# A second interleaving of two half-pipelines in the middle stages, with pads zeroed first and two row presets issued later

**Trace summary.** One profiled execution on the slowest core, in us unless ns is written; L12 is line 12 of the kernel. 1 busy time (PEld: TensorE's weight loads), 2 busy tenths in 40 slices (PEclk: granted clock), 3 DMA queues, 4 the chain that ended last, 5 costly groups with the idle time before them and its releaser, 6 DMA issues. The chain is left out here.

```text
span 1469.0 us, 30179 instructions
## 1 busy us (share of the span) xinstructions
PE 1091.3 (74%) x12753; PEld 708.1 (48%) x12753; DVE 830.8 (57%) x2013; ACT 561.5 (38%) x1035; POOL 223.0 (15%) x280
## 2 busy tenths in 40 slices
PE   4566747976975887986697798666778589998880
PEld 2125324556433436542455643445334378778780
DVE  2571265772196685158577218533354446589786
ACT  2212315223424533433523352331324255655550
POOL 4000010000040000013000004000120413446434
PEclk7686757987997898899799799666998799999995
DMA  3500002000000200000200000420001202323322
GB/s 75 143 2 5 1 15 61 30 2 4 15 1 14 62 30 4 17 1 6 69 17 16 4 15 1 107 88 1 14 15 43 98 33 62 116 69 96 98 80 57
DMA packets 64238, 58.27 MB, mean 40 GB/s; under 512 B 16368, under 2 KB 52008, under 8 KB 64040
## 3 DMA queue, kind: packets, MB, share of 16 engines
q1 hardware_dynamic: 60008, 47.96, 11.2%
q0 software_dynamic: 4096, 8.40, 1.9%
HBM read 28.84 MB, written 21.63 MB: 34 GB/s over the span
## 5 line engine op out<-in xcount | busy, mean ns | idle before, releaser
L487 POOL TENSOR_TENSOR dzsum<-dzsum,front 128x512 f32<-128x512 f32 x32 | 50.4, 1574 | 555.9 <-DVE front L1022 555.9
L2212 PE MATMUL PS<-middle,late_host 128*32 128x512 f32 x960 | 107.6, 601 | 21.7 <-DMA middle<-v_pad 17.9
L2844 PE MATMUL PS<-middle,hT 128*128 128x128 f32 x736 | 100.9, 281 | 8.9 <-DVE middle L1386 8.1
L1982 ACT ACTIVATE hT<-PS,middle 128x128 f32<-128x128 f32 x368 | 104.8, 378 | 2.7 <-PE PS L2832 1.4
L2832 PE MATMUL PS<-xt,middle 128*128 128x128 f32 x736 | 102.1, 284 | 1.0 <-issue 0.9
L2844 PEld LDWEIGHTS PS<-middle,hT 128*128 128x128 f32 x736 | 92.8, 196 | 17.5 <-issue 9.9
L2832 PEld LDWEIGHTS PS<-xt,middle 128*128 128x128 f32 x736 | 94.4, 201 | 1.9 <-issue 1.8
L551 POOL DMA_INDIRECT middle<-os_d,idx x64 | 66.3, 1037 | 107.8 <-DMA os_d<-middle 87.9
L2157 PE MATMUL PS<-middle 32*32 32x64 f32 (+1 forms) x3072 | 46.3, 216 | 41.9 <-issue 41.8
L2212 PEld LDWEIGHTS PS<-middle,late_host 128*32 128x32 f32 x960 | 31.3, 110 | 87.8 <-issue 82.8
L2157 PEld LDWEIGHTS PS<-middle 32*32 32x32 f32 x3072 | 42.8, 112 | 46.4 <-issue 46.0
(11 more groups left out here) (468 smaller groups left out, 2545.0 us busy)
## 6 DMA issues: line engine op xcount, KB each, us to landing
middle<-v_pad SPq DMA_DIRECT2D x64, 135.0 KB, 3.1
xs_d<-_attn_hidden_states_dram SPq DMA_DIRECT2D x2, 1472.0 KB, 9.4
middle<-xs_d SPq DMA_DIRECT2D x4, 576.0 KB, 5.0
os_d<-middle SPq DMA_DIRECT2D x4, 576.0 KB, 3.4
x_tc<-_attn_hidden_states_dram SPq DMA_DIRECT2D x4, 512.0 KB, 4.1
x_d<-front SPq DMA_DIRECT2D x4, 512.0 KB, 2.6
x2T_d<-xe SPq DMA_DIRECT2D x4, 512.0 KB, 3.1
swaT_d<-front SPq DMA_DIRECT2D x4, 512.0 KB, 2.9
```

The costliest lines, as they stand in the source:

```text
L487: pool.tensor_tensor(dzsum[:, :], dzsum[:, :], dz[:, t % 2, :], ALU.add).then_inc(s("dzsum"), 1)
L1982: act.activation(hT[g % 2][:, m * P:(m + 1) * P], banks(1 + g % 2)[:, m * P:(m + 1) * P], ACT.Relu, bias=w1s[:, g % 4, FH + m:FH + m + 1]) ...
L2212: mm = pe.matmul(banks(bank)[DH * c:DH * c + DH], tap_w[:, c, FIRQ[k] + q, :], vs[:, c, b, at:at + L], start=(q == 0), stop=(4 * q + 3 == k))
L2844: mm = pe.matmul(banks(6 + g % 2)[:, 0:D], hT[g % 2][:, m * P:(m + 1) * P], w2s[:, g % 3, m * P:(m + 1) * P], start=(m == 0), stop=(m == 3))
```

**Starting point.**

| what | value |
| --- | --- |
| time, median of 3 (lowest, highest) | 1476.26 us (1475.69, 1481.6) |
| the profiled execution, its span | 1470.97 us, 1469.0 us |
| TensorE matmuls busy | 1091.3 us, 74% |
| VectorE busy | 830.8 us, 57% |
| ScalarE busy | 561.5 us, 38% |
| granted TensorE clock, 0 to 75 us | 0.70 |
| the same, 585 to 626 us (stage 2) | 0.82; TensorE busy 38.02 of 41 us, VectorE 4.67 us |
| the same, 626 to 697 us (end of stage 2) | 0.94; TensorE busy 53.05 of 71 us, VectorE 53.99 us |

**Reference program.**

```python
x = _layernorm(x + _L0_attn_ref(x, ...))   # convolutions, delta rule by chunks of 32, FIR filters, gate
x = _layernorm(x + _L0_ffn_ref(x, ...))    # per sequence: 2 of 8 experts
x = _layernorm(x + _L1_attn_ref(x, ...))   # windowed attention; a memory MLP trained by one step
x = _layernorm(x + _L1_ffn_ref(x, ...))    # per token: 2 of 8 experts

# L0 attention
q = silu(_causal_dwconv(hidden_states @ w_q, conv_q_w))      # k and v alike
delta_out, _S = _delta_rule_chunkwise(q, k, v, beta)
firs = [_causal_dwconv(v, f) for f in (fir1, fir3, fir7, fir15, fir31)]
streams = firs + [delta_out, v4]
gate_inp = concatenate([hidden_states, mean |streams|])
hmid = gelu(gate_inp @ gate_w1 + gate_b1)
wts = softplus(hmid @ gate_w2 + gate_b2) + GATE_EPS
wts = wts / sum(wts)
o = sum over streams of stream * wts
o = o * rsqrt(mean(o * o) + RMS_EPS) * norm_w;  return o @ w_o
# L1 attention: the loss is over all tokens of all sequences
out_swa = _swa(x_in, wq, wk, wv, wo)
grads = jax.grad(loss_fn)((w1, b1, w2, b2))   # loss: 0.5 * sum((mlp(x_in) - out_swa) ** 2)
```

**Modification.** In stage 0, GpSimd zeroes `v_pad`'s pad and those of v, k and q right after the identity matrix and before the other constants; the later stages do so as before. ScalarE waits for the constants after the three silu pieces and not before them. SyncE issues the two presets of `xs_d` behind stage 0's `vs` copies and not ahead of them. In the stages with both halves, the orders of pieces change: VectorE takes one `z_bias` and `slope` more ahead of the gate's logits and `scale_out(1)` ahead of `gradients`; ScalarE takes two `activations` between the halves of the gate's Gelu; TensorE's list is interleaved anew from `key_products(0)` on. No piece is added, and apart from the pads none changes inside.

```diff
@@ GpSimd
             pool.sem_inc(prepared, 1)
+            fill(v_pad[:, :, 0:PADF], 0.0)
+            def pads():
+                for t in (v_raw, k_raw, q_raw):
+                    pool.memset(t[:, :, 0:PADC], 0.0).then_inc(s("pads"), 1)
+            pads()
             fill(fir_w[:, 1:], 0.0)
...
-            fill(v_pad[:, :, 0:PADF], 0.0)
...
             def body(first, second):
-                if first:
+                if first and second:
                     pads()
@@ VectorE
                     error_sum()
+                    z_bias(1)
+                    slope(0)
                 if first:
                     gate_logits(0)
                     gate_logits(1)
                 if second:
-                    z_bias(1)
-                    slope(0)
-                if first:
-                    gate_weights()
-                if second:
                     z_bias(2)
                     slope(1)
+                if first:
+                    gate_weights()
+                if second:
+                    z_bias(3)
+                    slope(2)
...
                     scale_out(0)
+                    scale_out(1)
                 if second:
                     gradients()
                 if first:
-                    scale_out(1)
@@ ScalarE
-                    if not second:
-                        constants()
                     beta_half()
                     silu_v()
                     silu_k()
                     silu_q()
+                    if not second:
+                        constants()
...
-                    turned_probabilities(1, 1)
                 if first:
                     magnitude_1()
...
                 if second:
+                    turned_probabilities(1, 1)
...
                 if first:
                     statistics()
+                    gate_inner(0)
                 if second:
                     activations(0)
-                if first:
-                    gate_inner(0)
+                    error_rows()
+                    activations(1)
...
+                if first:
                     gate_inner(1)
...
                     softplus()
@@ TensorE
                     downs_of(0)
+                if first:
+                    key_products(0)
+                if second:
                     downs_of(1)
-                if first:
-                    key_products(0)
...
-                    scan(15, 16)
+                    scan(14, 15)
                 if second:
                     predict(0)
                     memory_inner(1, 0)
                     memory_inner(1, 1)
                 if first:
+                    scan(15, 16)
                     filter_statistics()
...
                     predict(1)
+                if first:
+                    gate_inner(0)
+                if second:
                     z_of(0)
-                if first:
-                    gate_inner(0)
-                    gate_inner(1)
-                if second:
                     error_rows()
                     da_of(0)
+                    z_of(1)
+                if first:
+                    gate_inner(1)
+                if second:
+                    gradient_2(0)
                 if first:
                     gate_logits(0)
-                    gate_logits(1)
...
                     da_of(1)
                     gradient_1(0)
+                if first:
+                    gate_logits(1)
...
@@ SyncE
                             sp_.dma_start(vs[...], v_pad[...]).then_inc(s("vs"), 16)
+                    if not second:
+                        for rows in xs_d:
+                            sp_.dma_start(rows, A["L0_attn_hidden_states"]...[0:XR, :]).then_inc(once("rows_set"), 16)
...
                     sp_.dma_start(tap_col[...], tap_row[...]).then_inc(once("tap_cols"), 16)
-            for rows in xs_d:
-                sp_.dma_start(rows, A["L0_attn_hidden_states"]...[0:XR, :]).then_inc(once("rows_set"), 16)
             for k in range(PAIRS + 1):
                 body(k < PAIRS, k > 0, k)
```

More of the change, by code:

```diff
@@ L487, in add_dz @@
                 pool.tensor_tensor(dzsum[:, :], dzsum[:, :], dz[:, t % 2, :], ALU.add).then_inc(s("dzsum"), 1)
-            def pads():
-                for t in (q_raw, k_raw, v_raw):
-                    pool.memset(t[:, :, 0:PADC], 0.0).then_inc(s("pads"), 1)
             def ones_column():
@@ L1127, in body @@
                 if second:
-                    z_bias(1)
-                    slope(0)
+                    z_bias(2)
+                    slope(1)
                 if first:
@@ L1132, in body @@
                 if second:
-                    z_bias(2)
-                    slope(1)
+                    z_bias(3)
+                    slope(2)
                 if first:
@@ L1139, in body @@
                 if second:
-                    z_bias(3)
-                    slope(2)
+                    z_bias(4)
                 if first:
@@ L1144, in body @@
                     product(1)
-                    product(2)
                 if second:
-                    z_bias(4)
                     slope(3)
                 if first:
+                    product(2)
                     add_product(2)
@@ L1153, in body @@
                         past_slopes()
-                    product(4)
                 if second:
@@ L1158, in body @@
                 if first:
+                    product(4)
                     add_product(4)
                     product(5)
-                    product(6)
                 if second:
@@ L1165, in body @@
                 if first:
+                    product(6)
                     add_product(6)
@@ L1882, in body @@
                     memory_inner(0, 3)
+                    memory_inner(1, 0)
+                    memory_inner(1, 1)
                 if first:
@@ L1885, in body @@
                 if second:
-                    memory_inner(1, 0)
-                    memory_inner(1, 1)
                     memory_inner(1, 2)
@@ L1891, in body @@
                     statistics()
+                    gate_inner(0)
                 if second:
                     activations(0)
+                    error_rows()
+                    activations(1)
+                    if not first:
+                        early_expert(0)
                 if first:
-                    gate_inner(0)
                     gate_inner(1)
@@ L1898, in body @@
                         past_hidden()
-                if second:
-                    error_rows()
-                if first:
                     softplus()
                 if second:
-                    activations(1)
-                    if not first:
-                        early_expert(0)
                     activations(2)
@@ L2543, in body @@
                     downs_of(0)
-                    downs_of(1)
                 if first:
@@ L2547, in body @@
                 if second:
+                    downs_of(1)
                     ups_of(0)
@@ L2608, in body @@
                 if first:
-                    scan(10, 13)
+                    scan(10, 12)
                 if second:
@@ L2614, in body @@
                 if first:
-                    scan(13, 15)
+                    scan(12, 14)
                 if second:
@@ L2637, in body @@
                     predict(1)
-                    z_of(0)
                 if first:
                     gate_inner(0)
+                if second:
+                    z_of(0)
+                    error_rows()
+                    da_of(0)
+                    z_of(1)
+                if first:
                     gate_inner(1)
                 if second:
-                    error_rows()
-                    da_of(0)
+                    gradient_2(0)
                 if first:
                     gate_logits(0)
+                if second:
+                    if not first:
+                        early_expert(0)
+                    da_of(1)
+                    gradient_1(0)
+                if first:
                     gate_logits(1)
@@ L2650, in body @@
                 if second:
[L2651 to L2656, removed]
                     z_of(2)
-                if first:
-                    turn_weights()
-                if second:
                     gradient_2(1)
@@ L2666, in body @@
                     z_of(3)
+                if first:
+                    turn_weights()
+                if second:
                     gradient_2(2)
+                    if not first:
+                        early_expert(2)
+                    da_of(3)
+                    gradient_1(2)
+                    z_of(4)
                 if first:
@@ L2671, in body @@
                 if second:
[L2672 to L2675, removed]
+                    gradient_2(3)
                 if first:
@@ L2679, in body @@
                         past_error()
-                if second:
-                    z_of(4)
-                    gradient_2(3)
-                if first:
```

(15 more changed lines are left out.)

**Forecast.** The prediction took TensorE's filters in stage 0 to wait for the copies of v, and VectorE to bound the middle stages' ends. Stage 0's 15 us and the middle stages' 9 us gave 1476 - 15 - 9 = 1452 us, range 1440 to 1464.

**Effect.** The edit saved 0.95% of the run time.

The changed kernel takes 1462.61 us, the median of 7 runs (1459.48 to 1469.14), against 1476.26 us. The ratio is 0.9905, with a 95% interval of 0.9876 to 0.9933: it is faster by about 14 us. The profiled execution has a span of 1460.8 us. That of before has 1469.0 us and was one of the quicker executions of its kernel, so the two profiles differ by 8.2 us only. The forecast was 1452 us with a range of 1440 to 1464 us: the time fell, by 14 us and not by 24, and lies 1.4 us inside the upper end of the range.

A forecast was written before the change was run, and what follows sets the result against it.

The forecast's parts named there:

- its two terms: Stage 0's filters starting earlier, 15 us gained, and the middle stages' new order, 9 us gained over three stages.
- the 15 counted: Stage 0: pads first and presets behind let TensorE's filters start at 46 to 50 us, not 63.9; 15 us gained.
- the copies' issuing: Stage 0, SyncE: issuing the shifted copies of v takes 12.7 us and, after the taps' 10.1 us, ends near 45 us.
- the scaled keys: Stage 0, VectorE: key scaling comes close behind the filters' start; in the slower case it ends last and leaves 8 us gain.
- 3 us a stage, 9 us for three: End of each middle stage: bias and slope, 2.8 us, fill VectorE's logits wait; net of table loads, 3 us gained.
- The scaling of the output taken ahead of the gradients: End of each middle stage, VectorE: one scaling, 0.6 us, goes ahead of the gradients.
- the counter case: ScalarE's tables and TensorE's later logits cost 5 us per middle stage, stage 0 leaves 8 us: about 1483 us; slower, chance 0.03.

The follow-up runs named there:

- the new end in the old kernel: The kernel before, with the new orders on TensorE, VectorE and ScalarE only from the memory MLP's second prediction on in the middle stages: 1481.74 us against 1476.16 us.
- The changed kernel with the old end put back: The changed kernel with the old orders on TensorE, VectorE and ScalarE from the memory MLP's second prediction on in the middle stages: 1456.81 us, ratio 0.9871.

**Why the time fell, and by less than it seemed.**

The measured outcome, 1476.26 to 1462.61 us, is a gain of stage 0 that exceeds a loss in the middle stages. Stage 0 gained since, with the pads zeroed first and the presets issued last, the copies of v land earlier and the filters on TensorE start at 45.14 us and not at 63.92. Stage 0's part alone took the kernel from 1473.84 to 1456.87 us; the new orders alone took it from 1476.16 to 1483.91 us. Their sum, -17.0 + 7.7 = -9.3 us, differs from the measured -13.7 us by what the intervals of the runs allow.

The forecast was 1476 - 15 - 9 = 1452 us, between 1440 and 1464 us. One of its two terms had the right mechanism and the other had the wrong sign. That the time still fell into the range, 1.4 us from its upper end, is in part luck: stage 0 gave 2 to 3 us more than the 15 counted, and the range was wide enough for the rest.

**Stage 0: right in mechanism, 3 us too small.** The prediction was that the filters on TensorE start at 46 to 50 us and no longer at 63.9, and that 15 us come back. They start at 45.14 us, and stage 0 is 18.26 us shorter. Pads zeroed behind all the constants had kept VectorE's first convolution waiting for 19.4 us, and with it the taps' transfers, SyncE's later issues and the filters. With the pads first but the row presets still ahead of the copies, the filters start at 54.75 us and the stage ends at 207.51 us, between 216.23 and 197.97 us: the pads give 8.7 us of the stage and the presets 9.5 us. Of the 18.8 us by which the filters start earlier, 8.95 us are the earlier start of the taps' transfers (at 21.99 us and not at 30.94) and the rest comes from the presets: 1.3 us of their issue, 2.4 us in the issue of the copies and 6.2 us in the landing of the last ones. What the prediction sized wrongly is the copies' issuing, 12.7 us in its sum; it is 10.28 us once the presets' traffic is behind. It put the end of GpSimd's constants near 26 us and said that they and the scaled keys hold part of the gain. They ended at 33.4 us, and TensorE waited 5.92 us for them with the key norms; but the wait for the copies, 3.6 us, was the last ahead of the filters, so neither held it. The convolution's 19.4 us didn't all return, as SyncE was busy with the weight loads until 21.9 us.

**The middle stages: wrong in sign.** The prediction put a bias and a slope, 2.8 us of VectorE, into the 7.96 us for which VectorE waits for the gate's logits, and counted a gain of 3 us a stage. Two things went otherwise.

First, the wait was no slack. TensorE ran through it without a pause: it was the time that TensorE took for what stands ahead of the logits. To feed the moved slopes TensorE had to run four products of 0.86 us ahead of the second logits, which came 3.44 us later (16.38 us after the error where it was 12.94), while VectorE had done only 2.8 us more by then. The prediction also said that VectorE hardly idles behind this wait; its other waits in the end of stage 2 before the change sum to 5.9 us, so VectorE was not the limit there throughout. So the waits didn't shrink. In stage 2 they rose from 13.9 to 15.1 us; over all profiled stages they are 14.7 us in the mean with the old order (9 stages) and 14.8 us with the new one (12 stages), at a mean granted clock of 0.92 in both. The gain was nothing.

Second, VectorE's own time grew, from 54.95 to 56.24 us in the mean, which is nearly all of the 1.4 us by which the ends grew. In each of the 12 new ends one operation of a slope runs into an addition on GpSimd and takes 2.46 to 2.49 us; in the 9 old ones it takes at most 1.36 us there, and 0.68 us when undisturbed. No run takes this meeting away by itself, so that it is the loss is read from the traces and not shown by an experiment.

Measured by itself, the new end in the old kernel costs 5.6 us, ratio 1.0048 (1.0028 to 1.0068). The changed kernel with the old end put back took 1456.81 us against 1473.84 us for the kernel before, 3.3 us more gain than the whole change; the intervals overlap.

The step of the sum that failed is thus "3 us a stage, 9 us for three": it is a loss of 1.9 to 2.6 us a stage (5.6 and 7.7 us over three). The scaling of the output taken ahead of the gradients, for which 0.6 us was counted, gave nothing: from the last slope's end to the end of stage 2 both kernels take 10.12 us.

**The side that was priced as the counter case.** It named ScalarE's tables and TensorE's later logits together at 5 us a stage. The logits did come later, by 3.44 us, but VectorE's waits in all didn't grow by it in the mean. The tables cost nothing that the traces show: TensorE has no gap while ScalarE makes the two added loads. Taking ScalarE's old order back, and with it these two loads of 1.28 us away, made the kernel 29 us slower. In the end of stage 2 VectorE then waited 26.7 us in place of 15.1: 5.16 us for the second activations, which stood behind the softplus, and 12.1 us for the logits in place of 6.4, since TensorE waited for the error's rows ahead of them and then ran at the lower clock. The Trainium skill says in "PSUM — Partial Sum Buffer", section "Engine vs sequencer instructions", that the queues of ScalarE, VectorE and GpSimd are strict FIFO and that TensorE's matmuls keep program order. That run agrees: ScalarE stood idle for 10.16 us ahead of the softplus, while the second activations, whose input was ready, stood behind it.

**It isn't the gate's chain either.** With the logits ahead of three of the four products, they came 2.3 us earlier and the time was 1463.49 us, no gain: VectorE waited 3.4 us more for the products behind them in the end of stage 2. With the gate's weights ahead of the second slope as well, they came 2.6 us earlier than in the changed kernel and the kernel took 1491.13 us, with 23.2 us of waits in the end of stage 2. In all these kernels the end of stage 2 lasts VectorE's waits plus 54.6 to 56.3 us. What differs by more than 2 us between orders is the waits, and an earlier start of the gate's chain didn't lower them.

**What stays open.** How the loss of the orders splits is known only roughly. Over all profiled stages, the part from the error to the stage's end takes 69.65 us in the mean with the old end (9 stages, 67.7 to 71.4) and 71.07 us with the new one (12 stages, 70.2 to 72.2); 1.42 us times three is 4.3 us of the 7.7 us. The part ahead of the error is 170.8 us in the mean in the old order (9 stages) and 171.7 us in the new one (21 stages), but it scatters from 167.6 to 174.8 us, and a loss there isn't shown.

**What to carry to other kernels.**

An engine's idle time ahead of a wait can be filled with profit only if the engine that it waits for has slack as well: look at what the releasing engine does in that stretch, and count the inputs of the moved piece on it. Look also at what the moved piece will then run beside: here a slope landed at the start of an addition on GpSimd. Look also for small fills and loads at the start whose place in a queue holds back a long chain; moving four fills, one wait and two transfers here was worth 17 us, more than twice the 7.7 us that the reordering of three engines cost. Parts of a change that act in different stages should be timed alone, since the whole, 14 us faster, hid a loss of 7.7 us.

**What the runs showed of the hardware that was not expected.**

A short VectorE operation can take over three times as long beside GpSimd. This is VectorE and then GpSimd in stage 2 of the changed kernel (timelines):

```profile
651.96 2.47 DVE L1017 SCALAR_TENSOR_TENSOR front<-front 128x512 f32<-128x512 f32 x1
```

```profile
651.52 2.36 POOL L487 TENSOR_TENSOR middle<-middle 128x1024 f32<-128x1024 f32 x1 [2.30 <-DVE middle L826]
```

The same operation takes 0.68 us elsewhere. It began 0.44 us after GpSimd's addition and ended 0.55 us after that one's end (654.43 and 653.88 us), as if it had waited for it. In the old order the same two met later in GpSimd's operation, 1.57 us after its start, and VectorE's took 1.36 us, again until 0.56 us after GpSimd's end:

```profile
666.69 1.36 DVE L1015 SCALAR_TENSOR_TENSOR front<-front 128x512 f32<-128x512 f32 x1
```

The 1.1 us between are the better part of the 1.3 us by which VectorE's own time grew in the mean. The Trainium skill states in "SBUF — State Buffer", section "Who interferes with whom", that a VectorE instruction with two inputs in SBUF contends with a GpSimd instruction that reads SBUF. Both do so here, and the trace agrees.

TensorE's clock falls to half for a few microseconds within the ends of the stages (granted clock 0.50 from 644.54 to 647.54 us before the change), in places that differ between executions of like order. With the old end, stages whose granted clock is 0.95 there last 67.72 to 68.87 us (four stages), two with 0.93 and 0.94 last 69.53 and 69.21 us, and three with 0.88 last 71.03 to 71.43 us. That is larger than the effect under study, so a single profile a side can mislead: the pair of profiles has the ends 2.15 us longer in the mean, and the 21 profiled ends in the mean by 1.42 us.
